# A four-head graph attention stage, rewritten as a pipeline of heads between its weight products

**Trace summary.** The page is one execution under the profiler, slowest core; times in us unless marked ns, Lnnn a source line. Parts: engine busy times, 40 slices in busy tenths (PEclk is TensorE's granted clock), DMA queues, the critical chain, the costliest instruction groups (busy, mean ns, idle before and its releaser), DMA issues.

```text
span 763.3 us, 12432 instructions
## 1 busy us (share of the span) xinstructions
PE 706.3 (93%) x4387; PEld 591.2 (77%) x4387; DVE 511.2 (67%) x862; ACT 442.9 (58%) x601; POOL 478.4 (63%) x268
## 2 busy tenths in 40 slices
PE   6999999989999999999889999897969999899996
PEld 3558889857777789899677777796859778698866
DVE  7982275399999943126499999735496644788363
ACT  3952453698888845445798888644343245363421
POOL 0003685689999967983899999957313258338820
PEclk9999999999999999999999999998989999999999
DMA  8031453261133024653333211346310435102301
GB/s 341 28 125 42 132 199 125 77 173 43 43 82 120 5 67 151 210 195 104 106 82 70 56 41 41 121 135 223 142 42 29 162 148 181 70 1 97 111 21 42
DMA packets 19455, 79.76 MB, mean 104 GB/s; under 512 B 3536, under 2 KB 3920, under 8 KB 19152
## 3 DMA queue, kind: packets, MB, share of 16 engines
q1 hardware_dynamic: 18832, 75.45, 30.6%
q10 hardware_dynamic: 576, 3.67, 1.2%
HBM read 65.74 MB, written 0.79 MB: 87 GB/s over the span
## 4 chain that ended last, share of the span: by engine, by line
PE 65%; DVE 18%; ACT 4%; POOL 4%; issue 4%; DMA 2%; SPq 2%; DVEq 0%; POOLq 0%; ACTq 0%
PE ps L308 12%; PE ps L309 12%; PE ps L310 12%; PE ps L593 8%; PE ps L610 6%; DVE prod L1532 5%; PE ps L488 3%; PE ps L411 3%; POOL fold L1276 2%; PE ps L574 2%; DMA lhs<-qgL 2%; DVE ru L1843 2%; ACT ps L1033 2%; PE ps L489 1%; POOL wL L1260 1%
## 5 line engine op out<-in xcount | busy, mean ns | idle before, releaser
L1260 POOL TENSOR_TENSOR wL<-wraw,wH 128x1536 fp32r<-128x1536 f32 x67 | 239.0, 3578 | 208.8 <-ACT wH L914 178.0
L1532 DVE TENSOR_TENSOR prod<-ps,qT 128x1024 f32<-128x1024 f32 x192 | 223.2, 1216 | 10.1 <-PE ps L610 7.4
L1276 POOL TENSOR_TENSOR fold<-prod 128x512 f32<-128x512 f32 x176 | 219.2, 1282 | 16.6 <-PE ps L610 15.1
L1033 ACT ACTIVATE ps<-ps 128x1024 f32<-128x1024 f32 x192 | 192.1, 1010 | 29.6 <-PE ps L593 25.7
L593 PE MATMUL ps<-sel,lhs 128*128 128x512 f32 x384 | 138.8, 445 | 17.0 <-DVE prod L1532 12.2
L914 ACT CAST wH<-wraw 128x1536 fp32r<-128x1536 f32 x70 | 103.4, 1478 | 84.2 <-PE ps L310 73.6
L610 PE MATMUL ps<-eye,fold 128*128 128x128 f32 x704 | 107.4, 276 | 2.5 <-POOL fold L1276 2.2
L610 PEld LDWEIGHTS ps<-eye,fold 128*128 128x128 f32 x704 | 87.8, 146 | 20.7 <-POOL fold L1276 2.1
L593 PEld LDWEIGHTS ps<-sel,lhs 128*128 128x128 f32 x384 | 58.3, 191 | 38.2 <-DVE prod L1532 29.5
L308 PE MATMUL ps<-wH,hTH 128*128 128x512 f32 (+1 forms) x216 | 80.8, 374 | 2.8 <-DVE hTL L1366 2.8
L309 PE MATMUL ps<-wL,hTH 128*128 128x512 f32 (+1 forms) x216 | 80.5, 373 | 0.0
(11 more groups left out here) (247 smaller groups left out, 1400.1 us busy)
## 6 DMA issues: line engine op xcount, KB each, us to landing
wraw<-in_weights SPq DMA_DIRECT2D x70, 768.0 KB, 4.4
lhs<-qgH SPq DMA_DIRECT2D x32, 96.0 KB, 2.8
lhs<-qgL SPq DMA_DIRECT2D x32, 96.0 KB, 2.4
lhs<-hgH SPq DMA_DIRECT2D x14, 192.0 KB, 2.7
lhs<-hgL SPq DMA_DIRECT2D x14, 192.0 KB, 3.1
arow<-in_att ACTq DMA_DIRECT2D x1, 2048.0 KB, 9.1
qT<-in_qT SPq DMA_DIRECT2D x1, 1536.0 KB, 8.4
arow<-in_att SPq DMA_DIRECT2D x2, 768.0 KB, 7.2
```

Source lines behind the costliest of these rows:

```text
L1033: act.activation(z, z, ACT.Sigmoid).then_inc(S("sig_ready"), 1)
L1260: pool.tensor_tensor(wL[:, i % SPL, :], wraw[:, i % RAW, :], f(wH[:, i % SPL, :]), ALU.subtract)\
L1276: pool.tensor_tensor(fold[:, k % FR, :], src[:, 0:CH // 2], src[:, CH // 2:CH], ALU.add)\
L1532: dve.tensor_tensor(prod[:, k % PR, :].rearrange("p (l n) -> p l n", n=NB), banks(2 * (k % ZR), 2).rearrange("p (l n) -> p l n", n=NB), q. ...
```

**Starting point.**

| what | before |
|---|---|
| time, median of 3 runs (lowest to highest) | 767.68 us (767.49 to 768.45) |
| profiled execution: own time / span | 765.17 us / 763.3 us |
| TensorE (PE) busy of the span | 706.3 us, 93% |
| VectorE (DVE) busy | 511.2 us, 67% |
| ScalarE (ACT) busy | 442.9 us, 58% |
| GpSimd (POOL) busy | 478.4 us, 63% |

**Task.**

```python
def _gat_layer(x, src, dst, W, a_src, a_dst, bias, concat):
    h = (x @ W).reshape(N, H, C)                       # 256 x 768 @ 768 x 2048; 4 heads of 512
    al_s = jnp.einsum('nhc,hc->nh', h, a_src)
    al_d = jnp.einsum('nhc,hc->nh', h, a_dst)
    e = jax.nn.leaky_relu(al_s[src] + al_d[dst], NEG_SLOPE)
    m = jax.ops.segment_max(e, dst, num_segments=N)
    ex = jnp.exp(e - m[dst])
    denom = jax.ops.segment_sum(ex, dst, num_segments=N)
    alpha = ex / (denom[dst] + 1e-16)
    out = jax.ops.segment_sum(h[src] * alpha[:, :, None], dst, num_segments=N)
    ...
h = elu(_gat_layer(x, ..., W1, heads=4, concat=True))  # 256 x 2048
out = _gat_layer(h, ..., W2, heads=1, concat=False)    # 256 x 2048 @ 2048 x 768
```

**Change tried.** The 4-head step is written anew as `heads_4` on four engines. Destinations lie on partitions. A head's scores start once its two half products stand, and its steps stand between the half products and the units of the next weight in each engine's list. The weights are divided by their sum ahead of a transpose, and outputs are plain fp32 matmuls that come out transposed; ELU is done by ScalarE, GpSimd and VectorE in PSUM. The parts `hL`, `ptL`, the selector sums and the dummy matmuls of this stage are gone. GpSimd subtracts each weight block, here and everywhere after the first three, in three instructions in place of one.

```diff
@@ TensorE
-            transposes(2)
-            for j in range(8):
-                if j >= 4 and j % 2 == 0:
-                    pe.wait_ge(S("gh_free"), j - 2)
-                wide(G2A + j, j % 2, g2a_bank(j // 2 * 2), hT[1], ("lnL", 6) if j < 2 else None)
-            pe.wait_ge(S("zsel_ready"), 1)
-            attention_T(2, H2, 2, 2, P, 4, (0, 0, 0, 0),
-                        "d2 f0 d3 f0 s0 f0 s1 o0 z0 s2 o1 s3 o2 z1 o3")
-            units_2()
+                def rows(m):
+                    pe.wait_ge(S("head_al"), m + 1)
+                    if m:
+                        pe.wait_ge(S("head_lr"), m)
+                    score_rows(m, 3, 0).then_inc(S("head_row"), 1)
+                def trans(m):
+                    pe.wait_ge(S("head_scaled"), m + 1)
+                    ...
+                            i = pe.transpose(ps[:, 4, st * N + dt * P:st * N + (dt + 1) * P],
+                                             pN[:, m % 2, dt, st * P:(st + 1) * P], identity)
+                def outputs(m):
+                    pe.wait_ge(S("head_pT"), m + 1)
+                    for half in range(2):
+                        if m:
+                            pe.wait_ge(S("gt_ready"), 2 * (m - 1) + half + 1)
+                        for k in range(2):
+                            c0 = m * C2W + (2 * half + k) * P
+                            for st in range(NT):
+                                i = pe.matmul(ps[:, half, k * N:(k + 1) * N], hG[:, st, c0:c0 + P], pG[:, m % 2, st, :],
+                                              start=st == 0, stop=st == NT - 1)
+                        i.then_inc(S("out_mm"), 1)
+                def units(j):
+                    if j == 0:
+                        pe.wait_ge(S("unit_al"), 2 * H2)
+                    for n in range(UPB * j, UPB * (j + 1)):
+                        kt = unit_order(CT2, BY2)[n][0]
+                        if kt // 2 >= seen[0]:
+                            pe.wait_ge(S("gt_ready"), kt // 2 + 1)
+                            seen[0] = kt // 2 + 1
+                        unit(G2B, n, 3, CT2, BY2)
+            heads_4("A0 A1 A2 r0 A3 A4 t0 r1 A5 o0 A6 t1 r2 A7 o1 u0 t2 r3 u1 o2 t3 u2 o3 u3 u4 u5 u6 u7")
@@ ScalarE: W rounds a weight block, H stores a half product, R X S V and e h are a head's steps
-            attention_T(H2, False, P, 32, (0, 0, 0, 0), G2B,
-                        "r0 r1 e0 r2 e1 c0 c1 r3 e2 c2 e3 c3 z0 b0 b1 b2 b3 z1 b4 b5 W3 b6 b7 W4 W5")
+            heads_4("W0 H0 H1 W1 W2 R0 H2 X0 H3 W3 S0 W4 V0 R1 H4 X1 H5 W5 S1 e0 e1 h0 h1 W6 V1 R2 H6 X2 H7 W7 S2 e2 e3 "
+                    "h2 h3 W8 V2 R3 X3 W9 S3 e4 e5 V3 h4 h5 W10 e6 e7 h6 h7")
@@ GpSimd
-                pool.tensor_tensor(wL[:, i % SPL, :], wraw[:, i % RAW, :], f(wH[:, i % SPL, :]), ALU.subtract)\
-                    .then_inc(S("w_lo"), 1)
+                for v in range(3):
+                    cs = slice(v * (BLK // 3), (v + 1) * (BLK // 3))
+                    m = pool.tensor_tensor(wL[:, i % SPL, cs], wraw[:, i % RAW, cs], f(wH[:, i % SPL, cs]), ALU.subtract)
+                m.then_inc(S("w_lo"), 1)
-            attention_T(0, P, 0, G2B, "p0 p1 p2 p3 g0 g1 g2 g3 W3 g4 g5 W4 g6 g7 W5")
+            for step in "L0 L1 L2 L3 L4 L5 t0 t1 L6 L7 t2 t3 L8 L9 t4 t5 L10 t6 t7".split():
+                if step[0] == "L":
+                    split_lo(G2A + 3 + int(step[1:]))
+                else:
+                    elu_low(int(step[1:]))
@@ VectorE
-            tiles_of(8, NAT_G2A, 2, H2)
-            attention_T(2, H2, 2, 2, P, 4, 1, f(cntS[:]), (0, 0, 0, 0),
-                        "x0 x1 B0 x2 x3 T0 B1 m0 m1 T1 w0 w1 m2 m3 w2 i0 w3 n0 n1 n2 n3 i1 g0 g1 n4 n5 g2 g3 "
-                        "n6 n7 g4 g5 g6 g7")
+                def weights(m):
+                    ...
+                    for dt in range(NT):
+                        i = dve.scalar_tensor_tensor(pN[:, m % 2, dt, :], ps[:, 2, dt * N:(dt + 1) * N], 1.0,
+                                                     cntT[:, dt, :], ALU.min, ALU.mult, accum_out=zG[:, dt, m:m + 1])
+                    link(i)
+                    link(dve.tensor_scalar(zG[:, :, m:m + 1], zG[:, :, m:m + 1], EPS_SM, None, ALU.add))
+                    dve.reciprocal(zG[:, :, m:m + 1], zG[:, :, m:m + 1]).then_inc(S("head_p"), 1)
+            heads_4("T0 T1 G0 M0 L0 C0 T2 P0 T3 G1 M1 L1 C1 T4 P1 T5 G2 g0 g1 l0 l1 M2 L2 C2 T6 P2 T7 G3 g2 g3 l2 l3 "
+                    "M3 L3 C3 P3 g4 g5 l4 l5 g6 g7 l6 l7")
```

More of the change, by code:

```diff
@@ L66 @@
 HW = C1 + 2
+HEADS = 5
 ES = 4
-W_LN, W_AL, W_ALT, W_B, W_BT, W_F, W_AL1, W_PT, W_U = 18, 13, 4, (4, 9), (6, 6), 4, 10, 20, 4
+W_LN, W_AL1, W_PT = 18, 10, 20
 LAGR = 2
@@ L73 @@
 FR = 3
-PS_ = 3
-SU = 4
 CH = NB * 32
@@ L186, in build @@
         wide.close()
-        hH = alloc(gl, "hH", [P, NT, H2 * C2W], F32R)
-        hL = alloc(gl, "hL", [P, NT, H2 * C2W], F32R)
+        four = gl.enter_context(ExitStack())
+        hG = alloc(four, "hG", [P, NT, H2 * C2W])
+        pN = alloc(four, "pN", [P, 2, NT, N])
+        pG = alloc(four, "pG", [P, 2, NT, N])
+        ex = alloc(four, "ex", [P, 2, 2, N])
+        r2 = alloc(four, "r2", [P, 2, N])
+        four.close()
+        last = gl.enter_context(ExitStack())
+        hH = alloc(last, "hH", [P, NT, D], F32R)
+        hL = alloc(last, "hL", [P, NT, D], F32R)
+        last.close()
+        gl.enter_context(nc.sbuf_tensor("wide_end", [P, 30848 // 4], F32))
         hT.append((alloc(gl, "hTH1", [P, KT, N], F32R), alloc(gl, "hTL1", [P, KT, N], F32R)))
@@ L213, in build @@
         e = alloc(ys, "e", [P, ES, NT, N])
-        ptH = alloc(ys, "ptH", [P, PS_, NT, N], F32R)
-        ptL = alloc(ys, "ptL", [P, PS_, NT, N], F32R)
-        rz = alloc(ys, "rz", [P, 2, 2, N])
+        ys.close()
+        e_end = gl.enter_context(nc.sbuf_tensor("e_end", [P, 2 * H2 * C2W], F32))
         zs = gl.enter_context(ExitStack())
@@ L220, in build @@
         arow2 = alloc(zs, "arow2", [P, 2, D])
[L221 to L224, removed]
         ps = ctx.enter_context(nc.psum_tensor("ps", [P, 8, 512], F32))
@@ L423, in natural, with wide @@
                 m.then_inc(S("w_used"), 1)
-            def wide(i, part, bank, a, fresh=None, tiles=NT):
+            def wide(i, part, bank, a, fresh=None, tiles=NT, free=None):
+                at = bank if callable(bank) else lambda t: bank + t
                 w_wait(i)
@@ L434, in wide @@
                 for t, kt in terms:
+                    if free and kt == 3 * part:
+                        free(t)
                     if fresh and kt // 2 >= seen:
@@ L437, in wide @@
                         pe.wait_ge(S(fresh[0]), fresh[1] + seen * (fresh[2] if len(fresh) > 2 else 1))
-                    m = mm3(pe, ps[:, bank + t, :], tuple(h[:, kt, t * P:(t + 1) * P] for h in a),
+                    m = mm3(pe, ps[:, at(t), :], tuple(h[:, kt, t * P:(t + 1) * P] for h in a),
                             tuple(q[:, kt % 3, :] for q in wb), kt == 0, kt == KT - 1)
@@ L467, in units_1 @@
                     unit(G1B, n, 1, KT, BY1)
[L469 to L478, removed]
             def count_tile(t, k, start, stop, by_act=None):
@@ L689, in _ @@
                         m.then_inc(S("hnT"), 1)
[L692 to L767, removed]
-                    m.then_inc(S("rz_mm"), 1)
-                for step in order.split():
-                    k = int(step[1])
-                    if step[0] == "d":
-                        drows(a, k, gs)
-                    elif step[0] == "f":
-                        keep_warm(W_F, k)
-                    else:
-                        {"s": sums, "o": outputs, "z": rzrow}[step[0]](k)
-                nh[0] += heads
@@ L850, in attention_1 @@
                 n = H1 + a // 2
-                keep_warm(W_AL1, 7)
-                pe.wait_ge(S("al_ready"), a + 1)
-                score_rows(0, 0, 0).then_inc(S("rows_mm"), 1)
-                keep_warm(W_PT, 7)
-                exp_transposes(n, 0, 7)
+                row, tr, warm_bank, fin = one_head_banks(a)
+                keep_warm(W_AL1, warm_bank)
+                pe.wait_ge(S("al_ready"), a // 2 + 2)
+                score_rows(0, row, 0).then_inc(S("rows_mm"), 1)
+                keep_warm(W_PT, warm_bank)
+                exp_transposes(n, 0, tr)
                 pe.wait_ge(S("gh_hi"), (6, 17)[a // 2])
@@ L862, in attention_1, with heads_4, product, free @@
                                 pe.wait_ge(S("pT_ready"), H1 + 2 * (a // 2) + st + 1)
-                            m = pe.matmul(ps[:, 2 * dt + fc, 0:w], pT[:, 0, st, dt * P:(dt + 1) * P],
+                            m = pe.matmul(ps[:, fin + 2 * dt + fc, 0:w], pT[:, 0, st, dt * P:(dt + 1) * P],
                                           hN[:, st, fc * 384:fc * 384 + w], start=st == 0, stop=st == NT - 1)
                     m.then_inc(S("fin_mm"), 1)
+            def heads_4(order):
+                seen = [0]
+                def product(j):
+                    m = j // 2
+                    def free(t):
```

(219 more changed lines are left out.)

162 lines of the change are left out of this document (26 added, 136 removed).

**Forecast.** TensorE was taken to bound the kernel only in part, the heads' chain setting the middle's end; overlapped, the stage nears TensorE's 86.6 us instead of 109.1. So 767.7 - 22.5 + 5 gives about 750 us, 743 to 757 eight times in ten.

**Effect.** Faster: a run takes 1.2% less time than it did.

The changed kernel takes 760.07 us, median of four runs (758.4 to 763.66), against 767.84 us for the kernel before (767.49 to 768.45). The ratio is 0.9883 with a 95% interval of 0.9849 to 0.9918: about 9 us faster by the ratio, 7.8 by the medians, where 17.7 us were forecast. The profiled execution took 758.4 us, with a span of 756.6 us.

The account below looks back on a forecast made before the run.

Parts of the forecast that it names:

- 17.7 us were forecast: Whole kernel: 767.7 us less 22.5 saved in the stage plus 5 for stalls, about 750 us; faster with chance 0.93.
- the 91.6 that the forecast comes to for it: Stage of the change: 86.6 us of TensorE's real work plus 5 us left for stalls, where it took 109.1.
- the heads' chain, not TensorE, set the end of the middle part before: Between products and last units, 645.4 to 707.8 us: VectorE, ScalarE and GpSimd set the end; TensorE called busy 55.7 of 62.4.
- TensorE's real work in the stage: Half products 33.6 us, 288 unit matmuls 34.3, fp32 outputs 15.1, score rows and transposes 3.6: sum 86.6 us.
- The fp32 outputs: Heads' outputs on TensorE: 32 plain fp32 matmuls of 256 columns, two instructions each, about 15.1 us.
- The 5 us left for stalls: TensorE's waits in the stage for scores and ELU, set a little below 6.7 us idle in the middle stretches before.
- GpSimd's ELU "still fits": GpSimd in the stage: 53.1 us subtracting, 18.7 waiting and some 10 of ELU still fit into 92 us.
- cutting GpSimd's blocks in three changes little: GpSimd's weight blocks: subtracting each in three instructions should change little elsewhere.
- The way to the slower side: TensorE waits 3.55 us for a GpSimd block at four heads and eight ELU pairs: 43 us, kernel 788; slower, chance 0.05.

**Why the prediction was right in its direction and wrong in its size.**

**The main cause of the measured outcome.** The change is faster because the heads' steps on ScalarE, VectorE and GpSimd run beside TensorE's products. With all steps of a head kept but the interleaving taken out, the stage took 120.1 us instead of 100.6, against 109.0 before the change, and the whole kernel 782.88 us. It is faster by only 9 us because the ELU step on GpSimd takes a good part of that overlap back: with this one step moved to VectorE the stage took 92.0 us, close to the 91.6 that the forecast comes to for it, and the kernel 753.76 us.

**That the heads' chain, not TensorE, set the end of the middle part before: right.** The chain of waits of the kernel before ends that part on VectorE and GpSimd:

```profile
700.71 1.66 DVE ru L1843
702.39 0.44 DVE gTH L1844
702.90 1.28 POOL gTL L1296
704.18 3.45 POOL wL L1260
707.77 0.36 PE ps L308
```

With some 60 dummy matmuls gone and the heads laid out anew, TensorE's busy time in the stage fell from 102.3 to 89.1 us, its idle time rose from 6.7 to 11.5, and the stage became 8.4 us shorter.

**TensorE's real work in the stage, forecast at 86.6 us: right.** With the ELU step cut to a few columns, when the clock stayed at its higher level, 2.4 GHz, TensorE was busy for 85.96 us. The fp32 outputs, priced from the single-head step's instructions at 15.1 us, took 14.6.

**The 5 us left for stalls: this is the step that failed.** They came to 14.0 us. TensorE waited 11.5 us, and two short spells at 1.2 GHz added about 3 (some sixteen unit matmuls in each, 0.21 us apart in place of 0.12); the sum of the work had been priced some half a us too high. The prediction named the right places, the first units waiting for the last scores (3.5 us) and the last outputs for an ELU (1.9 us), and missed the wait of 3.1 us ahead of the second head's outputs and that of 2.1 us ahead of the last transposes. It sized the stalls from the idle time of another schedule, the kernel before, instead of following one head's round through the new lists. Such a round took 17.3 us, with no step of TensorE in it. With the ELU step moved to VectorE the waits of 3.1, 2.1 and 1.9 us shrank to 0.4 together, and that of 3.5 us stayed: the last scores stand in VectorE's list behind the third head's steps, and no run put them earlier.

**That GpSimd's ELU "still fits": a sum where a chain was asked.** The prediction added 53.1 us of weight blocks, 18.7 of waiting and some 10 of ELU and found them below the stage's length. The ELU took 15.2 us, 1.93 us a step, but even that fits: GpSimd was busy for 69.7 of 100.6 us. The cost is that a pair of steps, 3.8 us, comes behind a weight block of 3.76 us, ScalarE stands still for up to 4.6 us until VectorE has finished the ELU, and the next head's eviction stands behind it in ScalarE's list. With the first three pairs put one block earlier in the same list the stage took 95.5 us; with the step cut to 0.25 us in its old place, 92.4. The Trainium skill, GPSIMD Engine Reference, section 4.1 (Engine selection), sends elementwise work on a tile to VectorE and calls a one-input operation on GpSimd roughly line-rate. The trace agrees with the choice of engine: the same step took 0.95 us in the mean on VectorE. It does not bear out the rate: the one-input step took 1.93 us on 128x512 fp32, about twice VectorE's time and more than the two-input subtraction on the same shape, 1.29 us.

**What was not foreseen: the clock.** The new stage has no dummy matmuls, and after its waits TensorE ran for some 3.4 us twice at 1.2 GHz. With dummy matmuls put into the four waits the stage's mean clock was 1.00 and its length still 100.6 us: the loss lay in time that the other engines set. In the profiled execution the last part of the program, with the same work on TensorE, took 43.9 us against 42.5 at a mean clock of 0.95 against 0.99, which is why the span shrank by 6.7 us and not by 8.4. Why the clock fell there was not tried.

**That cutting GpSimd's blocks in three changes little: right for this kernel.** With whole blocks the kernel took 761.75 us, not told apart from 760.07; the stage was 1.9 us longer, all of it TensorE's busy time at a lower clock, and TensorE's idle time was the same.

**The way to the slower side**, twelve waits of a whole GpSimd block each, 43 us, was the right kind of wait, but far too long: a step behind a GpSimd block did hold the heads, and with the ELU step off GpSimd the stage became 8.6 us shorter, not 43.

**What to carry to other kernels.**

When several in-order engines pass one head's data around, add up one head's round, with the list of each engine as it stands, and compare it with TensorE's work per head; busy sums that fit did not show it here. The engine that does the bulk work of a stage was a bad place for a short step that others wait for; ahead of the bulk in its list the step cost less. Holding the clock up with dummy matmuls brought nothing here, where other engines set the pace.

**What the runs showed of the hardware.**

GpSimd's one-input operation with two arithmetic steps, 128x512 fp32, took 1926 ns in the mean, its two-input subtraction 1287 ns. One of VectorE's operations on 128x2 elements took 0.16 us where no weight block ran beside it, with the heads taken out from between the products, and 1.20 us in the mean beside GpSimd's pieces of 1.29 us; with whole blocks, 3.48 us each, another such operation took 2.82 us in place of 0.64. The Trainium skill, SBUF — State Buffer, section "Who interferes with whom", says that VectorE and GpSimd share a pair of ports as an exclusive lock for a whole instruction; the longer waits behind longer blocks agree with that.
